# Layer 1's norm done tile by tile inside layer 0's attention and between the first feed-forward columns

**Profiler page.** The page is one execution under the profiler, slowest core; times in us unless marked ns, Lnnn a source line. Parts: engine busy times, 40 slices in busy tenths (PEclk is TensorE's granted clock), DMA queues, the critical chain, the costliest instruction groups (busy, mean ns, idle before and its releaser), DMA issues.

```text
span 2577.9 us, 40044 instructions; the slowest of 8 cores (2546.6 to 2577.9 us)
## 1 busy us (share of the span) xinstructions
PE 2355.4 (91%) x13510; PEld 964.6 (37%) x13510; DVE 1028.7 (40%) x1512; ACT 1128.7 (44%) x1443; POOL 461.0 (18%) x569
## 2 busy tenths in 40 slices
PE   5979999999598999999998369999999898999996
PEld 3435554455243222222222234444444343333332
DVE  5663333333411444554544622201110246765545
ACT  4423333333012898888886321111111003667773
POOL 3344444444243000000000111100110000000000
PEclk9989999999898999999999679999999999999998
DMA  7047556635434001111111452201210121221102
GB/s 257 13 146 228 175 189 229 212 109 181 139 115 155 17 18 30 50 34 46 46 46 34 163 164 74 82 9 41 76 63 1 58 78 34 61 71 53 50 21 82
DMA packets 82671, 235.25 MB, mean 91 GB/s; under 512 B 27616, under 2 KB 27648, under 8 KB 77744
## 3 DMA queue, kind: packets, MB, share of 16 engines
q0 software_dynamic: 51088, 149.00, 18.5%
q1 hardware_dynamic: 31392, 83.70, 10.0%
HBM read 386.21 MB, written 41.68 MB: 166 GB/s over the span
## 4 chain that ended last, share of the span: by engine, by line
PE 80%; DMA 6%; DVE 6%; issue 3%; ACT 2%; DVEq 2%; POOL 1%; another core or an unknown queue 0%; SPq 0%; ACTq 0%; POOLq 0%
PE pb L886 9%; PE pst L861 9%; PE pb L765 6%; PE pst L748 6%; PE pst L752 6%; PE pb L890 6%; PE pst L642 5%; PE pb L677 5%; PE pb L814 5%; PE pst L652 4%; PE pb L834 4%; PE pb L802 3%; PE pst L786 2%; ACT a16t L1043 2%; DMA a16t<-l_wgu,idx 1%
## 5 line engine op out<-in xcount | busy, mean ns | idle before, releaser
L1043 ACT ACTIVATE a16t<-pst 128x1024 bf16<-128x1024 f32 (+1 forms) x832 | 756.0, 979 | 213.7 <-PE pst L863 144.7
L886 PE MATMUL pb<-a16t 128*64 128x512 bf16 (+1 forms) x832 | 325.9, 392 | 1.8 <-DVE a16t L1360 1.8
L887 PE MATMUL pb<-a16t 128*64 128x512 bf16 (+1 forms) x832 | 326.0, 392 | 0.0
L861 PE MATMUL pst<-a16t 64*128 64x512 bf16 (+1 forms) x832 | 310.3, 373 | 13.6 <-ACT a16t L1043 13.0
L863 PE MATMUL pst<-a16t 64*128 64x512 bf16 (+1 forms) x832 | 312.0, 375 | 0.0
L891 PE MATMUL pb<-a16t 128*64 128x512 bf16 (+1 forms) x832 | 307.3, 370 | 0.0
L890 PE MATMUL pb<-a16t 128*64 128x512 bf16 (+1 forms) x832 | 306.0, 368 | 0.8 <-DVE a32t L1361 0.8
L1367 DVE RECIPROCAL a32t<-a32t 128x512 f32<-128x512 f32 x64 | 214.6, 3353 | 6.5 <-issue 0.9
L1289 DVE TENSOR_TENSOR a16t<-a32t,pst 128x512 bf16<-128x512 f32 x96 | 66.0, 688 | 364.7 <-PE pst L752 364.7
L861 PEld LDWEIGHTS pst<-a16t 64*128 64x128 bf16 x832 | 76.9, 92 | 330.1 <-issue 328.5
L748 PE MATMUL pst<-xn_sb,a16t 128*128 128x512 bf16 x768 | 184.5, 384 | 10.9 <-DMA a16t<-l_u 10.9
(11 more groups left out here) (168 smaller groups left out, 3459.8 us busy)
## 6 DMA issues: line engine op xcount, KB each, us to landing
y_d<-g_sb SPq DMA_DIRECT2D x79, 256.0 KB
a16t<-l_wq POOLq DMA_DIRECT2D x64, 256.0 KB, 2.9
a32t<-x_res SPq DMA_DIRECT2D x32, 512.0 KB, 4.0
a16t<-l_g POOLq DMA_DIRECT2D x48, 256.0 KB, 2.9
a16t<-l_u POOLq DMA_DIRECT2D x48, 256.0 KB, 3.1
a32t<-x_in SPq DMA_DIRECT2D x22, 512.0 KB, 4.7
x_res<-a32t SPq DMA_DIRECT2D x16, 512.0 KB, 5.4
out<-a32t SPq DMA_DIRECT2D x16, 512.0 KB, 4.9
```

Source lines behind the costliest of these rows:

```text
L861: t.matmul(ps[:, f:512], a16t[0:64, k0:k0 + 128], a16t[0:64, q0 + f:q0 + TC], start=True, stop=not diag)
L886: t.matmul(pb4[0:64, f:TC], a16t[:, v0:v0 + 64], pa, start=st, stop=sp)
L887: t.matmul(pb4[64:128, f:TC], a16t[:, v0 + 64:v0 + 128], pc, start=st, stop=sp)
L1043: s.activation(a16t[:, pt:pt + 2 * TC].rearrange("p (h w) -> p h w", w=TC)[:, :, f:TC], pst[i % 2][:, 0:1024].rearrange("p (h w) -> p h w" ...
```

**Timings so far.**

| | us |
|---|---|
| three runs of the kernel, median (lowest to highest) | 2582.25 (2576.89 to 2752.3) |
| the profiled execution | 2580.41 |
| its span on the slowest core, core 7 | 2577.9 |
| spans of the eight cores | 2546.6 to 2577.9 |
| PE, DVE, ACT, POOL busy | 2355.4, 1028.7, 1128.7, 461.0 |
| one pass of layer 0's attention (VectorE's eviction at 1337.30 to that at 1355.55) | 18.25 |
| granted TensorE clock from 1480 to 1500, in the norm | 0.50 |

**Task.**

```python
xn = layernorm(x)
s = attention(xn)             # layer 0: 16 heads on 4 KV heads, rope; layer 1: causal
g = silu(feed_forward(xn))    # layer 0: 16 experts, 4 per row, and shared ones; layer 1: 3072 wide
x = x + s * g
```

**Modification.** The norm of layer 1 no longer loads anything: it reads the finished rows in the buffers from which they are stored. For the first eleven tiles, VectorE takes the statistics of a tile at the end of an even pass of layer 0's attention (`v_stat1`), GpSimd the power, VectorE applies it in the next pass between the eviction of Q and its rope (`v_apply1`), TensorE turns the tile behind the pass's last unit with eight transposes into the Q projection's PSUM bank (`t_turn1`), and VectorE copies it to `xn_sb` (`v_turned1`). The feed-forward starts when the first eight tiles are there. Its first columns (`ic` 1 to 12) carry between them the last eight output projections, their fusing and the last five tiles (`t_late`, `v_late`). The feed-forward's buffers lie elsewhere in SBUF, so that the first two columns of weights load during the attention; the down weights load once the output projections are done. ScalarE has no part in the norm any more. The kernel after begins layer 1's loop of matmuls without the calls `q_norm(q, 1)`, `t_norm(t, 1)`, `s_norm(s, 1)` and `v_norm(v, 1)`. The core of the diff:

```diff
--- before.py
+++ after.py
...
@@ -187,10 +186,14 @@
         y_sb = [g_sb[:, 12288 + 1024 * i:13312 + 1024 * i] for i in range(3)]
         e_osi, e_osu = [3072, 3584], [4224, 4736]
 
-        f_ogb, f_oub = [0, 1024], [2048, 3072]
-        f_od = 4096
-        f_ohp = f_od + NIC1 * 1024
-        f_osilu = [0, TC]
+        f_ogb, f_oub = [4096, 5120], [6144, 7168]
+        f_od = 12288
+        f_oh = [36864 + 1024 * ic if ic < 21 else (ic - 21) * 1024 for ic in range(NIC1)]
+        f_osilu = [2 * TC, 3 * TC]
+        NLOOP = 11
+        o_xl = [20480 + 1024 * (tt % 2) if tt < NLOOP else 8192 + 1024 * (tt % 4) for tt in range(16)]
+        xlp = pb6[:, :].bitcast(BF16)
+        xlq = pb7[:, :].bitcast(BF16)
 
         def xn(hc, t0, n):
             return xn_sb[:, hc * T + t0: hc * T + t0 + n]
...
@@ -356,8 +351,8 @@
         def g_rstd(g, L, k):
 
             g.wait_ge(a_st[L], k + 1)
-            m = o_sm + k % 4 * 16
-            g.tensor_tensor(a32t[:, m + 14:m + 15], a32t[:, m + 13:m + 14], cst32[:, C_EPS:C_EPS + 1],
+            sm, m = (a32t, o_sm + k % 4 * 16) if L == 0 else (rt, k % 4 * 16)
+            g.tensor_tensor(sm[:, m + 14:m + 15], sm[:, m + 13:m + 14], cst32[:, C_EPS:C_EPS + 1],
                             ALU.pow).then_inc(a_sd[L], 1)
 
         def g_shared(g, c):
...
@@ -406,12 +401,15 @@
                 for ic in range(NIC1):
                     k = sc * NIC1 + ic
                     wp = ic % 2
-                    if k == 0:
-                        norm_done(g, 1)
                     if k >= 2:
                         g.wait_ge(f_h, 2 * (k - 1))
                     g.dma_start(out=a16t[:, f_ogb[wp]:f_ogb[wp] + 1024], in_=l1_g2[ic]).then_inc(f_ldg[wp], 16)
                     g.dma_start(out=a16t[:, f_oub[wp]:f_oub[wp] + 1024], in_=l1_u2[ic]).then_inc(f_ldu[wp], 16)
+                    if k == 1:
+                        g_rstd(g, 1, 9)
+                        g_rstd(g, 1, 10)
+                    if sc == 0 and ic in (2, 4, 6, 8, 10):
+                        g_rstd(g, 1, 10 + ic // 2)
 
         def g_kv(g, a):
 
...
@@ -453,6 +450,8 @@
                         in_=a.wo.rearrange("p r c -> r p c")).then_inc(c_wo[L], 16)
             for qi in range(2, 32):
                 g_wq(g, a, qi)
+                if L == 0 and qi >= 14 and qi % 2 == 0:
+                    g_rstd(g, 1, (qi - 14) // 2)
 
         def g_end(g):
             g.wait_ge(s_cst, 80)
...
@@ -509,14 +500,17 @@
 
         def q_ffn(q):
 
-            norm_done(q, 1)
+            q.wait_ge(c_opj[0], 256)
+            q.wait_ge(a_tr[1], NLOOP)
             for ic in range(NIC1):
                 q.dma_start(out=a16t[:, f_od + ic * 1024:f_od + (ic + 1) * 1024], in_=l1_d2[ic]).then_inc(f_ldd, 16)
 
         def q_att(q, a):
             L = a.L
             ffn_done(q, L)
-            norm_done(q, L)
+            if L == 1:
+                q.wait_ge(c_st8[0][0], 16 * 8)
+                q.wait_ge(c_st8[0][1], 16 * 8)
             for tt in range(18):
                 if tt < 16:
                     if tt >= 2:
...
@@ -586,21 +579,32 @@
...
+        def t_turn1(t, tt):
+
+            t.wait_ge(a_ap[1], tt + 1)
+            if tt < NLOOP:
+                t.wait_ge(c_qr[0], min(2 * tt + 14, 32))
+                bank = xlp
+            else:
+                bank = xlq if tt % 2 else xlp
+                t.wait_ge(a_evv[1], tt - 1)
+                if tt == NLOOP:
+                    t.wait_ge(c_fuse[0], 24)
+            for hc in range(NHC):
+                i = t.transpose(bank[:, hc * 128:hc * 128 + 128],
+                                a16t[:, o_xl[tt] + hc * 128:o_xl[tt] + hc * 128 + 128], cst16[:, B_ID:B_ID + 128])
+            i.then_inc(a_tr[1], 1)
 
...
@@ -731,9 +735,22 @@
             t.wait_ge(c_vev[0], 16)
             t_combine(t)
 
+        def t_late(t, ic):
+
+            if 1 <= ic < 9:
+                grp = 23 + ic
+                if grp >= 26:
+                    t.wait_ge(c_fuse[0], grp - 1)
+                for p2 in range(8):
+                    t_out_mm(t, atts[0], grp, p2, pb[4 + grp % 2])
+            if ic in (3, 5, 7, 9, 11):
+                t_turn1(t, (ic + 19) // 2)
+
         def t_ffn(t):
-            norm_done(t, 1)
+            t.wait_ge(a_evv[1], 8)
             for sc in range(2):
+                if sc:
+                    norm1_done(t)
                 for ic in range(NIC1):
                     k = sc * NIC1 + ic
                     wp = ic % 2
...
@@ -752,7 +769,12 @@
                             i = t.matmul(pb[2 + tcc], a16t[:, f_oub[wp] + hc * 128:f_oub[wp] + (hc + 1) * 128],
                                          xn(hc, t0, TC), start=(hc == 0), stop=(hc == NHC - 1))
                         i.then_inc(f_u, 1)
+                    if sc == 0:
+                        t_late(t, ic)
                 t.wait_ge(f_h, 2 * NIC1 * (sc + 1))
+                if sc == 0:
+                    norm1_done(t)
+                    t.wait_ge(c_fuse[0], 32)
                 for b in range(16):
                     n = sc * 16 + b
                     if n >= 4:
...
@@ -760,7 +782,7 @@
                     if n == 0:
                         t.wait_ge(f_ldd, 16 * NIC1)
                     for ic in range(NIC1):
-                        h0 = f_ohp + ic * 1024 + b // 2 * 128
+                        h0 = f_oh[ic] + b // 2 * 128
                         w0 = f_od + ic * 1024 + b % 2 * 512
                         i = t.matmul(pb[4 + n % 4], a16t[:, h0:h0 + 128], a16t[:, w0:w0 + 512],
                                      start=(ic == 0), stop=(ic == NIC1 - 1))
...
@@ -811,6 +833,8 @@
                 t.wait_ge(c_qw[L][wp], 16 * (qi // 2 + 1))
                 if qi:
                     t.wait_ge(c_qr[L], qi)
+                if L == 0 and qi >= 14 and qi % 2 == 0:
+                    t.wait_ge(a_evv[1], (qi - 12) // 2)
             i = t.matmul(pb6[:, :], a16t[:, a.wqb[wp] + hc * 128:a.wqb[wp] + (hc + 1) * 128],
                          xn(hc, qi // 8 * TC, TC), start=(hc == 0), stop=(hc == NHC - 1))
             if hc == NHC - 1:
...
@@ -846,6 +870,8 @@
                 if u == 9 and qi >= 9:
                     t.wait_ge(c_fuse[a.L], qi - 8)
                 t_out_mm(t, a, qi - 8, u - 9, pb7[:, :])
+                if a.L == 0 and u == 16 and qi >= 11 and qi % 2:
+                    t_turn1(t, (qi - 11) // 2)
 
         def t_scores(t, a, i):
 
...
@@ -919,6 +945,8 @@
                 if i:
                     t_av(t, a, i - 1)
             t_av(t, a, ntile - 1)
+            if L == 0:
+                return
             for grp in range(24, 32):
                 if grp >= 27:
                     t.wait_ge(c_fuse[L], grp - 3)
...
@@ -1014,6 +1039,7 @@
                 s.activation(g_sb[:, g0:g0 + 512], pb[n % 8], AF.Silu).then_inc(e_gev, 1)
 
         def s_ffn(s):
+            s.wait_ge(c_qr[0], 32)
             for sc in range(2):
                 for m in range(2 * NIC1):
                     n = sc * 2 * NIC1 + m
...
@@ -1022,6 +1048,7 @@
                         s.wait_ge(f_h, n - 1)
                     s.activation(a32t[:, f_osilu[m % 2]:f_osilu[m % 2] + TC], pb[m % 2],
                                  AF.Silu, scale=DQ).then_inc(f_si, 1)
+                s.wait_ge(c_fuse[0], 32)
                 for b in range(16):
                     n = sc * 16 + b
                     g0 = (sc * 8 + b // 2) * 1024 + b % 2 * 512
...
@@ -1046,46 +1073,71 @@
...
+        def v_stat1(v, tt):
+
+            m, xo = tt % 4 * 16, 8 * TC + tt % 2 * 1024
+            v.drain()
+            v.bn_stats(rt[:, m:m + 6], a32t[:, xo:xo + 512])
+            v.bn_stats(rt[:, m + 6:m + 12], a32t[:, xo + 512:xo + 1024])
+            v.drain()
+            v.bn_aggr(rt[:, m + 12:m + 14], rt[:, m:m + 12])
+            v.drain()
+            v.tensor_scalar(rt[:, m + 13:m + 14], rt[:, m + 13:m + 14], EPS, None,
+                            ALU.add).then_inc(a_st[1], 1)
+
+        def v_apply1(v, tt):
+
+            m, xo = tt % 4 * 16, 8 * TC + tt % 2 * 1024
+            v.wait_ge(a_sd[1], tt + 1)
+            v.scalar_tensor_tensor(rt[:, m + 15:m + 16], rt[:, m + 12:m + 13], -1.0,
+                                   rt[:, m + 14:m + 15], ALU.mult, ALU.mult)
+            if tt >= 2:
+                v.wait_ge(a_tr[1], tt - 1)
+            v.drain()
+            v.tensor_scalar(a16t[:, o_xl[tt]:o_xl[tt] + 1024], a32t[:, xo:xo + 1024],
+                            rt[:, m + 14:m + 15], rt[:, m + 15:m + 16], ALU.mult, ALU.add).then_inc(a_ap[1], 1)
+
+        def v_turned1(v, tt):
+
+            v.wait_ge(a_tr[1], tt + 1)
+            bank = xlq if tt >= NLOOP and tt % 2 else xlp
+            v.tensor_copy(xn_sb[:, :].rearrange("p (h t) -> p h t", t=T)[:, :, tt * 128:(tt + 1) * 128],
+                          bank.rearrange("p (h t) -> p h t", t=128)).then_inc(a_evv[1], 1)
 
...
@@ -1276,6 +1328,17 @@
                                         a32t[:, w:w + 1], None, ALU.mult)
```

(140 more changed lines are left out.)

**After the run.** Faster: a run takes 2.4% less time than it did.

Over ten runs each the kernel after took 2518.63 us (median) and the kernel before 2583.35 us; compared with each other the ratio is 0.9758, with a 95% interval of 0.9711 to 0.9804, some 62 us of 2580 (51 to 75 us). So the kernel is faster, clear of the noise; whether by over 2% the interval leaves just open. The profiled execution took 2500.0 us, the one before 2580.41 us.

A forecast was written before the change was run, and what follows sets the result against it. TensorE was taken to bound the kernel on both sides of the change, except in the stretch behind layer 0's attention. 2582 us, less 82 there, plus 10 for eleven turns in the attention, gave 2510 us, range 2494 to 2534.

The forecast's parts named there:

- two terms: Eleven turns in layer 0's attention, 10 us in all; five turns, down-weight stall and some waits before the first down matmul, about 10 us.
- The turns inside the attention: Eleven turns moved into layer 0's attention, where PE has no room: 0.6 to 1 us each, as much for waits, 10 us.
- The feared chain: Attention: turn and next Q projection share one PSUM bank; closing late adds 4 us to each of 22 passes, 2598 us; slower 0.03.
- 2 to 3 us were forecast: VectorE in the attention: statistics, apply and copy add some 2 to 3 us to a pass and fit its 6.8 us wait.
- The waits in the columns: Up to the end of the first gate and up columns: five turns, down-weight stall (2.75 us and a slow group), some waits, about 10 us.
- the place of the gain and the path: Attention's end to the end of first gate and up columns: feed-forward starts at about 1407, 272 us become 190, 82 us less.

**Why the prediction was right, and which two terms were off.**

**The main cause.** The kernel after is faster because TensorE no longer stops between layer 0's attention and layer 1's feed-forward. Before, 98.4 us lay between the end of the last value matmul and the first feed-forward matmul, with 32 us of work for TensorE in them; after, the feed-forward starts at once, and TensorE is busy for 92 of the same 98.4 us. From the last value matmul to the first down matmul the time falls from 271.9 to 195.15 us (medians of the cores). The attention pays 5 us for it. Together that is 72 us, inside the 51 to 75 us of the measured ratio (0.9758, 0.9711 to 0.9804). The forecast was 2510 us, 72 us less, in a range of 2494 to 2534; the median of all runs was 2518.63 us. The 10 us between the stages' 72 and the ratio's 62 lie within the scatter of the part ahead of the attention.

**It is the place of the work, and not the way through HBM.** With the norm left in its old place and only its reload and the wait for the last store taken away (so that it worked on whatever its buffers held), that stretch fell by 17.5 us, and TensorE was still idle for 50.6 of the 82.5 us ahead of the feed-forward, mostly behind VectorE and ScalarE. With only the first weights loaded early it fell by 5.5 us. Even if both add up, that is 23 of 77 us. With the eleven tiles inside the attention, but the tail and the last five tiles put together ahead of the feed-forward, the stretch was 211.6 us: of the 77 us, 16.5 come from letting feed-forward columns run behind that tail, and the other 60 are there already with eleven tiles done inside the attention, no reload and early weights. Those 60 also hold the norm's new division of work (transposes on TensorE, apply and copy on VectorE alone); no run separates it.

**The clock.** Over the 98.4 us the granted clock was 0.61 before and 0.99 after. Before, it was 0.50 (1.2 GHz) while the turns came one by one; after, it was 1.00 (2.4 GHz) while matmuls followed each other. The first feed-forward matmuls took 3.57 us for eight before and 1.90 us after. An estimate from the rows puts the half clock at 12 us of the 77 at most: 6.4 us in the 16 turns (1.01 us against 0.61 at the full clock), 2 us in the 64 output projections, 4 us in the first feed-forward matmuls. The Trainium skill, "TensorE: Matmul & The Clock Gate", Part 1: The HAM clock gate, says that an idle array is held at 1.2 GHz and that activity releases it; the trace agrees.

**The turns inside the attention: right that they fit, twice too dear.** It was said that eleven turns would cost 10 us, half of it for waits. They cost 5 us (the attention took 551.6 us before, 556.6 after), 0.45 us for each turn and no wait at all. The feared chain, in which a turn stands behind VectorE's apply and rope, closes in time. The timeline of VectorE after shows a pass with statistics and the next with apply and copy:

```profile
1346.70 0.69 DVE L1115 BATCH_NORM_STATS2 rt<-a32t 128x6 f32<-128x512 f32 x1
...
1360.75 0.81 DVE L1132 TENSOR_SCALAR a16t<-a32t,rt 128x1024 bf16<-128x1024 f32 x1
...
1368.28 0.69 DVE L1139 COPY xn_sb<-pb 128x1024 bf16<-128x1024 bf16 x1 [3.81 <-PE pb L605]
1371.46 0.69 DVE L1427 CAST a16t<-pb 128x512 bf16<-128x512 f32 x1 [2.49 <-PE pb L917]
```

With its small steps each kind of pass has some 1.7 us more work (2 to 3 us were forecast), and 2.49 us are still left idle ahead of the last row.

**The waits in the columns: too cheap.** The five turns, the stall behind the down weights and some waits were put at about 10 us. Beside 180 us of matmuls they measured 15 us (195 - 180). The step that failed is to carry over a wait of the kernel before, where one column stood 2.75 us for its weights while the down weights loaded. After, two delays met in the twelfth column, which waited 6.07 us (4.5 to 7.6 on the cores) and then took 3.57 us for its first eight matmuls in place of 1.89 us: the granted clock, 1.00 when the wait began, was 0.50 when they ran (from 1503.86 to 1507.20). GpSimd issued its weights behind the norm's power, for which it waits 10.5 us for VectorE's statistics, some 4 us after the buffer was free; earlier columns hide this behind output projections, this one has none. And the 24 loads of down weights run at the same time, so that a column's weights land later. All loads of the page of the kernel after, and those of its window 1480:1530 (KB each, median us to landing):

```profile
a16t<-l_g POOLq DMA_DIRECT2D x48, 256.0 KB, 3.0
a16t<-l_u POOLq DMA_DIRECT2D x48, 256.0 KB, 3.1
...
a16t<-l_d SPq DMA_DIRECT2D x24, 256.0 KB, 11.0
a16t<-l_g POOLq DMA_DIRECT2D x5, 256.0 KB, 6.5
a16t<-l_u POOLq DMA_DIRECT2D x5, 256.0 KB, 6.7
```

With the power issued behind the loads the stretch fell by 7.5 us, with the down weights spread over the columns by 5.3 us, with both by 10.2 us to 184.95 us (one execution each, eight cores); there, on one core, TensorE was busy for 182.33 of 184.86 us. The Trainium skill, "DMA: Bandwidth & Descriptors", section Issuing engines are not separate DMA queues, says that loads of different engines run on the same 16 DMA engines and interleave; the landing times agree.

The two errors, 5 us too much in the attention and 5 us too little in the columns, cancel in the sum: that it comes out at 72 us in both is luck, while the place of the gain and the path are as forecast.

**What to carry to other kernels.**

Where the matmul engine stops behind a serial chain of small steps over tiles, ask first which tiles are finished long before the last one, and put their steps between matmuls of the stage that makes them; here that gave more than cutting the reload. Then let the next stage start on the part of its input that is ready, and run the tail between its first columns. When an in-order engine that issues loads is also given arithmetic of another chain, look at what that arithmetic waits for: a small operation ahead of a load holds the load until its own input is there, here for some 4 us.

**What the runs showed of the hardware that was not expected.**

Eight transposes of 128 x 128 between other matmuls took 0.45 us to the start of the next matmul at clock 1.00, 56 ns each, and 0.61 us to the end of the last. The Trainium skill, "TensorE: Matmul & The Clock Gate", Part 4: PE-mode transpose, puts one at about 275 ns within a kernel. That is one from start to end, for which the rows here have 219 ns; in a stream the next starts after 56 ns, and the measurement decides what it costs. The transposes are not faster than matmuls with an identity: eight took 1.01 us to the end of the last at clock 0.50 by either, the matmuls in the kernel before and the transposes where the tail ran ahead of the feed-forward.

VectorE copied 1024 bf16 values per partition out of PSUM in 0.69 us, as long as it took for 512 f32 values (both rows stand in the timeline above). The Trainium skill, "VectorE: DVE Perf Modes", section Why PSUM operands drop a tier, allows twice the rate for such a bf16 source and single rate for fp32; the trace agrees.

The stage ahead of the attention ended between 817.7 us and 890.4 us in the cores of the executions with the turns in the attention, while the attention behind it took 556.4 to 556.8 us in all of them. Why it scatters was not looked into.
